# Four edits to an attention and expert kernel: the order of its first products, its loads of places, its last prefix sums and its last drain

### What is the reference?

```python
x = x + attention(layernorm(x))          # A = (q k^T)^2 * causal mask; o = A v / (sum A + eps); o @ Wo
xf = layernorm(x)                        # 4096 tokens of width 128
scores = softmax(xf @ gate_w + gate_b)   # 8 experts, the two best are kept as weights wi
for i in range(8):
    h = relu(xf * wi @ w1[i] + b1[i]);  y = h @ w2[i] + b2[i]      # 128 -> 512 -> 128
    out = where(wi > 0, y, out)          # so the higher numbered of the two experts counts
x = x + out
```

### What does the change do?

- Queries of batch 0 (`project_q(0)`, `copy_q(0)`) stand ahead of `centre_gate`; `gate_output` and `project_v(0)` stand behind the first group of scores of batch 0, so `copy_gated_output` stands behind `square(0, 0)`. TensorE's waits for `gate_made` 3 and `dve_const` 5 ahead of the periods go; the former is put ahead of the first `weigh`.
- SyncE loads w1 of tile 16 ahead of the second table. The 22 entries of `row_i` are loaded as 4, 4, 4, 4, 4 and 2 in place of 6 and 16. Behind the rows of tile 17 comes its w1, then the rows of 18, 19 and 20; from there rows run three tiles ahead of w1.
- `prefix(NP - 1)`, the last pair's, stands behind `go_down(7)` in place of ahead of `transpose_xw(10)`.
- The block is closed with `no_gpsimd_drain=True`.

```diff
-        block = ctx.enter_context(nc.Block())
+        block = ctx.enter_context(nc.Block(no_gpsimd_drain=True))
...
-            for t in range(W1, WAVE - 1):
+            for t in range(W1, WAVE):
                 load_w1(t, e[t])
             e = e + experts(sp, 1)
-            SOON = 6
-            row = row + loaded(sp, row_i[1][0:1, 0:SOON], E * REGION)
+            LEAD, SOME = 4, 4
+            def places(t):
+                t -= WAVE
+                return loaded(sp, row_i[1][0:1, t:min(t + SOME, TILES - WAVE)], E * REGION)
+            row = row + places(WAVE)
             sp.wait_ge(rows_out[1], 16 * (NP - EARLY) * PT)
-            for t in range(WAVE, WAVE + 2):
-                load_rows(t, row[t])
-            load_w1(WAVE - 1, e[WAVE - 1])
-            row = row + loaded(sp, row_i[1][0:1, SOON:TILES - WAVE], E * REGION)
-            for t in range(WAVE + 2, TILES):
-                load_rows(t, row[t])
-                load_w1(t - 2, e[t - 2])
-            for t in range(TILES - 2, TILES):
-                load_w1(t, e[t])
+            for t in range(WAVE, TILES):
+                for n in range(WAVE if t == WAVE else t + LEAD - 1, min(t + LEAD, TILES)):
+                    if n == len(row):
+                        row = row + places(n)
+                    load_rows(n, row[n])
+                    if n == WAVE:
+                        load_w1(t, e[t])
+                if t > WAVE:
+                    load_w1(t, e[t])
...
             copy_xnT(0)
+            copy_q(0)
             copy_gate()
-            copy_gated_output()
...
+                if core == 0:
+                    copy_gated_output()
-                if new is not None:
+                if new is not None and new > 0:
                     copy_q(new)
...
+                    if b == 0:
+                        pe.wait_ge(gate_made, 3)
...
             pe.wait_ge(attn_w, ATTN_WEIGHTS)
+            project_q(0)
             centre_gate()
-            gate_output()
-            pe.wait_ge(gate_made, 3)
-            pe.wait_ge(dve_const, 5)
...
                     score_group(core, 0)
-                if new is not None:
+                if core == 0:
+                    gate_output()
+                    project_v(0)
+                if new is not None and new > 0:
                     project_q(new)
...
-                if t == 8:
-                    prefix(NP - 1)
                 if t + 2 < TILES:
                     transpose_xw(t + 2)
                 if t:
                     go_down(t - 1, e[t - 1])
+                if t == 8:
+                    prefix(NP - 1)
```

More of the change, by code:

```diff
@@ L1131, in _ @@
                     score_group(core, 0)
-                if new is not None:
+                if core == 0:
+                    gate_output()
+                    project_v(0)
+                if new is not None and new > 0:
                     project_q(new)
-                    if new > 0:
-                        project_k(new)
+                    project_k(new)
                 if core is not None:
```

### What does the profiler show before the change?

How to read it: one execution, slowest core, us unless ns; L and a number is a source line. 1 busy time by engine, 2 the same in 40 slices (tenths; PEclk the granted TensorE clock), 3 DMA queues, 4 the chain that set the end, 5 groups by cost and what they waited for, 6 DMA issues and landing times.

```text
span 288.2 us, 9161 instructions
## 1 busy us (share of the span) xinstructions
PE 259.3 (90%) x3141; PEld 208.9 (72%) x3141; DVE 181.4 (63%) x726; ACT 170.7 (59%) x297; POOL 165.4 (57%) x190
## 2 busy tenths in 40 slices
PE   1978999999999999999999997889989959999970
PEld 0666677677777777777777775558978959999970
DVE  5551543794794794794795798597778525555540
ACT  2156766767767667667677676545645525565620
POOL 6064354564686686686676666841877724454451
PEclk9999999999999999999999999999999979999995
DMA  5799999999100000000000000456752388676200
GB/s 151 212 317 344 359 359 358 358 356 347 40 21 19 2 21 22 2 19 21 3 22 21 2 19 21 137 152 170 227 159 94 105 245 262 169 205 188 87 16 0
DMA packets 31580, 40.58 MB, mean 141 GB/s; under 512 B 3330, under 2 KB 24356, under 8 KB 31536
## 3 DMA queue, kind: packets, MB, share of 16 engines
q1 hardware_dynamic: 29264, 35.76, 40.4%
q0 software_dynamic: 2272, 4.25, 4.3%
HBM read 17.98 MB, written 22.48 MB: 140 GB/s over the span
## 4 chain that ended last, share of the span: by engine, by line
PE 80%; ACT 9%; DVE 3%; DMA 2%; issue 2%; POOL 1%; POOLq 0%; ACTq 0%; DVEq 0%; SPq 0%
PE sc L1007 32%; PE av L1007 22%; PE p L1007 22%; ACT scores L396 9%; PE p L1010 5%; DMA w_t<-in_L_ffn_w 1%; DMA rows<-in_L_attn_hidden_states 1%; POOLq L76 0%; DVE logit L713 0%; POOL out L558 0%; DVE shifted L717 0%; DVE hT L936 0%; POOL rstd L529 0%; DVE scaled L711 0%; DVE xn L613 0%
## 5 line engine op out<-in xcount | busy, mean ns | idle before, releaser
L396 ACT ACTIVATE scores<-sc 128x1536 f32<-128x1536 f32 x64 | 92.9, 1451 | 48.9 <-PE sc L1007 48.9
L520 POOL TENSOR_SCALAR_AFFINE_SELECT scores<-scores 128x1024 f32<-128x1024 f32 x64 | 70.7, 1107 | 49.9 <-ACT scores L396 49.6
L1007 PE MATMUL sc<-q_sb,k_sb 32*128 32x256 f32 (+1 forms) x1024 | 60.5, 350 | 6.9 <-ACT scores L396 5.6
L1007 PEld LDWEIGHTS sc<-q_sb,k_sb 32*128 32x128 f32 x1024 | 46.8, 186 | 22.6 <-ACT scores L396 16.1
L558 POOL DMA_INDIRECT out<-y_sb,xr x39 | 38.7, 994 | 31.6 <-DVE y_sb L948 25.2
L1007 PE MATMUL av<-scores,v_ext 128*32 128x256 f32 (+1 forms) x1024 | 48.7, 329 | 0.6 <-POOL scores L520 0.4
L467 ACT ACTIVATE hT<-sc,b_sb 128x128 f32<-128x128 f32 x78 | 24.5, 364 | 36.7 <-PE sc L1007 36.7
L1007 PE MATMUL sc<-xwT,w_t 128*128 128x128 f32 x312 | 42.2, 279 | 3.0 <-DMA w_t<-in_L_ffn_w 3.0
L652 DVE TENSOR_SCALAR k_sb<-p,parity 128x512 f32<-128x512 f32 x32 | 22.5, 745 | 33.7 <-PE p L1007 33.7
L545 POOL DMA_INDIRECT expert_rows<-rows,slot_i x32 | 32.3, 1008 | 17.9 <-DVE slot_i L797 10.2
L1007 PEld LDWEIGHTS sc<-xwT,w_t 128*128 128x128 f32 x312 | 38.7, 195 | 3.2 <-DMA w_t<-in_L_ffn_w 3.2
(11 more groups left out here) (136 smaller groups left out, 332.9 us busy)
## 6 DMA issues: line engine op xcount, KB each, us to landing
expert_rows<-pad_rows SPq DMA_DIRECT2D x11, 1572.0 KB, 17.7
w_t<-in_L_ffn_w SPq DMA_DIRECT2D x39, 256.0 KB, 3.7
xr<-expert_rows SPq DMA_DIRECT2D x39, 65.5 KB, 3.0
rows<-in_L_attn_hidden_states SPq DMA_DIRECT2D x16, 128.0 KB, 2.9
out<-y_sb,xr POOLq DMA_INDIRECT x39, 3.0
b_sb<-in_L_ffn_b SPq DMA_DIRECT2D x1, 512.0 KB, 5.6
expert_rows<-rows,slot_i POOLq DMA_INDIRECT x32, 2.4
wk_sb<-in_L_attn_Wk SPq DMA_DIRECT2D x1, 128.0 KB, 2.2
```

Of the source, the lines that this page charges most:

```text
L396: nc.scalar.activation(scores[g][:, :, :, :].rearrange("p c a t -> p c (a t)"), sc[:, :, 0:SW], ACT.Square, scale=Q_SCALE).then_inc(square ...
L520: nc.gpsimd.affine_select(out=scores[g][:, :, 0:2, :], in_=scores[g][:, :, 0:2, :], compare_op=ALU.is_ge, fill=0.0, base=0, pattern=[[0, G ...
L1007: return nc.tensor.matmul(o, lhsT=l, rhs=r, start=start, stop=stop)
```

### How fast was the old version?

| | us |
|---|---|
| median of 3 runs | 289.87 (288.72 to 290.40) |
| profiled execution: its time | 290.06 |
| profiled execution: its span, first to last instruction | 288.2 |

### Did it help?

The edit saved 3.4% of the run time.

The changed kernel takes 279.60 us (median of 4 runs, 279.19 to 280.59) against 289.86 us (288.72 to 290.40) for the kernel before: ratio 0.9656, 95% interval 0.9618 to 0.9694. The forecast was 278.6, range 277.0 to 283.6. The profiled execution took 279.19 us, its span 277.1, so 2.09 us lie outside the span; before it was 290.06, 288.2 and 1.86.

The account below looks back on a forecast made before the run. TensorE was taken as the bound, with four fifths of the span's last chain. Terms 1.8 + 0.9 + 4.2 + 4.4 = 11.3 us off the profiled 290.06 gave 278.8, stated as 278.6 for the runs' median; range 277.0 to 283.6.

Parts of the forecast that it names:

- The start, 1.8: Start, up to the second scores: reordered products and an earlier clock rise bring them 1.8 us earlier, carried on from there.
- The last sentence of the prediction: Next most likely failure: a wait for rows or w1 not seen because the stall in tile 17 hid it; no size.
- rival D: Start: TensorE's clock rises no earlier than before; 280.1 us, 1.5 above the forecast; chance 0.06.
- Tile 8, 0.9: Tile 8: transpose and products down fill TensorE's 0.99 us wait for the last pair's one-hot; gain 0.9 us.
- Tile 17, 4.2: Tile 17: earlier w1 removes TensorE's wait and slow clock, worth 4.65 us; tile 18's w1 0.35 late, so 4.2.
- price per place: SyncE's loads of places: 0.22 us a place behind fresh transfers, from the load of 16; 0.86 for four, taken as 0.9.
- rival B: Tile 18: first load of four holds SyncE 2.8 us, so TensorE waits there for w1; 280.4 us; chance 0.17.
- The end, 4.4: Block's close: without GpSimd's drain SyncE comes last and the span ends at about 283.8, gaining 4.4 us.
- Rival C: End: GpSimd's remaining work is waited for behind the span, so dropping the drain saves no time; 283.0 us; chance 0.22.
- Rival E: SyncE: each load of places waits for the w1 issued ahead to land, starving TensorE; 291.7 us; chance 0.05.
- A: Whole kernel: the forecast itself, all four terms as given, 278.6 us; chance 0.50.

Follow-up runs that it names:

- pads-first runs: Changed kernel with the loads of w2 and the two biases issued behind the pad rows on SyncE: 278.79 us, ratio 0.9588; run again 279.73 us, 0.9583.
- eighteen places at once: Changed kernel with the places of tiles 21 on loaded as one load of 18 instead of in fours: 280.38 us, ratio 0.9669.
- products without use with the pads behind w2: Changed kernel plus ten unused identity products on TensorE at the start, pad rows left behind the second layer's weights: 279.80 us, ratio 0.9600.
- SyncE's order of before: Changed kernel with SyncE's loads of places (6 and 16) and of w1 in the order before the change: 285.56 us, ratio 0.9835.

### Why was the prediction right, and where it was not?

**The start, 1.8.** The step to the second scores was right, with 2.24; 1.36 of it reached tile 0. What failed is the sentence behind it: "From 17.71 on scores and squares alternate, so the gain is carried on." I looked for what could be late up to the first `weigh`, at 24 us, and no further. At 78.48 the trace of before had a scatter that waits for a transfer with a start of its own; its row showed no wait, since GpSimd came there when the pads had been in for about 1 us (the estimate above). A GpSimd that comes 2.2 earlier runs into it. The last sentence of the prediction named such a wait, but looked for it in tile 17.

**The clock at the start.** I took its rise for a property of the program and gave rival D 0.06. It rose late in 2 of 9 profiled executions with the new start and no added products, and the pads-first runs fall 5 to 7 by their times. The one trace of before could not show that. With the pads where the change has them a late rise costs 0.5 to 1.5 us, not 2.3, since the pad rows take back part of what an early one gives: tile 0 began at 193.61 in the one such profile, at 192.08 and 193.10 in the two of the changed kernel itself. The Trainium skill ("TensorE: Matmul & The Clock Gate", Part 1: The HAM clock gate) says that the point of the rise varies between runs of one kernel; the two profiles of the pads first, with the rise at about 10 and 16 us, agree.

**Tile 8, 0.9.** Right, and so was taking less than the 1.0 of the wait: 1.22 at tile 8, of which 0.24 to 0.31 is given back by tile 16, so 0.95 to 0.98. That VectorE is what takes it back, as I feared, no run shows.

**Tile 17, 4.2.** The mechanism was right, the term 0.6 short: a load of four was priced at 0.9 and took 0.30 to 0.40, so tile 18's w1 was not late at all and the whole 4.65, and a little, came back. My price per place, and rival B, rested on one long load whose length no count of places explains. (The 0.48 named for a load of four in what was expected of eighteen places at once is the load of two.) There is little room behind it: in the profile of the products without use with the pads behind w2, TensorE waited 0.70 us for tile 19's w1.

**The end, 4.4.** Right to 0.04. What I gave as the drain's price, work that GpSimd has left over, was not right: the drain took its 5.87 also when GpSimd had waited for its results. Rival C fell by the time outside the span, which grew by 0.23. The Trainium skill ("Runtime: NRT & Kernel Launch", The ~15µs preamble/postamble breakdown) puts a barrier behind the kernel that waits for all engines; these runs do not show it wait for this work.

**Rival E** did not happen: loads are 0.3 to 0.5 us and SyncE runs ahead. (Its time was mis-added: 13.4 above A is 292.0, not 291.7. Nothing else hangs on it.)

**The sum.** 11.3 became 10.87: the start brought 0.44 less than its term and tile 17 0.62 more, the last tiles took 0.49 longer, and 0.23 more lies outside the span. The 0.49 does not come with the change: tile 19 to the last took 37.67 in this profile and 37.68 in that of SyncE's order of before, but 37.19 in the same kernel run again and 37.16 to 37.34 in the other eleven. That the total came so near is in part luck, since the start's shortfall and tile 17's surplus, two errors of different causes, nearly cancel.

### What carries over to other kernels?

Before an early gain is carried to the end, look down the queue of every engine for the first instruction that waits for something with a clock of its own, such as a long transfer, and compare when it lands with when the engine would now come; a row with no wait may have less room than the gain. A drain that lies last is worth its length only down to the next engine's arrival, so read that one's time beside it. Where a stage depends on when TensorE's clock rises, one profile shows one of the cases; times of several runs in two groups are a reason to profile one of each.

### What was not expected of the hardware?

- GpSimd's drain took 5.9 us, counted from the end of its last transfer's issue, and 5.87 from its own start where GpSimd had first waited for the results; at the program's start it took 0.17. Leaving it out was not paid for behind the span.
- With the same instructions the clock rose at about 10 us in one execution and at about 16 in another. The row of busy times gives the granted clock as 1.00 even where the products run at the lower level, here from 14 to 17 us in the profile with the late rise (the last three numbers are clock, DMA share and GB/s):

```profile
14.00:17.00 3.00, 3.00 (x13) 2.72 (x14) 1.47 (x9) 1.66 (x3) 0.00 (x0) 1.00 1.05 369
```

- A VectorE instruction of 0.2 us took 2.84 once, while GpSimd worked beside it. It was not tried by itself.
- Loads of 4, 17 and 18 places took 74 to 99 ns a place and loads of two about 240 (0.47 to 0.48 us); 16 took 3.40 and 3.45 us in two traces.
